# A message-passing layer with segment maximum: the rows selected by TensorE become a stream of 12,800 edges of their own, kept with features in partitions

### Which function is being tuned?

```python
h = relu(layernorm(x))                        # 6250 nodes x 128 features
msgs = h[dst] @ Wd + h[src] @ Ws + edge_weight[:, None] * ww + bm    # 106250 edges, sorted by dst
agg = segment_max(msgs, dst)                  # nodes without edges get 0
out = x + relu(h @ W1a + agg @ W1b + b1) @ W2 + b2
```

### Which lines change?

The first 12,800 edges leave the partitioned stream and become a stream of 25 chunks of 512 consecutive edges. Their selected rows stay transposed (features in partitions, edges along the row): one operation adds the weighted term, one scan with the mask as a row gives the running maximum, TensorE transposes the result, ScalarE copies it, and ScalarE's queue stores it to m. The other 93,696 edges, 732 columns, go through 183 slots in a ring of 7, all gathered. The mask row, the weights and the indices of a chunk are broadcast to all partitions by three DMAs. The selectors have 14 buffers, the selection two PSUM buffers; the selectors of chunk c + 1 are made during pass c. The count takes one matmul for each column instead of two, and is shifted once at the end. The projection groups stand behind chunks 1 to 7, one each, and VectorE adds the bias. The keys of the carry and the adding of b2 move to other places in VectorE's order.

```diff
-SLOTS = 8
+SLOTS = 7
-RING = 7
+CHUNKS = 25
+NB = CHUNKS * EW
+JA = CH - NB // P
+NSLOT = JA // G
+RING = 14
...
+        def load_chunk(queue, c, half):
+            queue.dma_start(src_rows[:, half, :], row_of(src, c)).then_inc(rows_in[half], 16)
+            queue.dma_start(w_rows[:, half, :], row_of(ew, c)).then_inc(rows_in[half], 16)
+            queue.dma_start(keep_rows[:, half, :], row_of(keep_tab, c)).then_inc(rows_in[half], 16)
...
# ScalarE
+            def keep_rows_of(c, half, first=False):
+                act.wait_ge(turned, c + 1)
+                if not first:
+                    act.wait_ge(b_stored[1 - half], 16 * ((c + 1) // 2))
+                nc.scalar.copy(turned_rows[:, :, :], ps_rows[half]).then_inc(rows_kept, 1)
+                act.wait_ge(rows_kept, c + 1)
+                act.dma_start(m_tab[bass.ds(c * EW, EW), :].rearrange("(j p) f -> p j f", p=P),
+                              turned_rows[:, :, :]).then_inc(b_stored[half], 16)
...
+            for c in range(CHUNKS + 1):
+                signs(BLOCKS * c, 0, c == 0)
+                signs(BLOCKS * c + 1, 1, c == 0)
+                if c:
+                    keep_rows_of(c - 1, (c - 1) % 2, c == 1)
+                    if c + 1 < CHUNKS:
+                        load_chunk(act, c + 1, (c + 1) % 2)
+                signs(BLOCKS * c + 2, 0)
+                signs(BLOCKS * c + 3, 1)
+                if c < NTG:
+                    turn_h(c)
...
# VectorE
+            split_group(0)
+            hot_code(0, 0, 1)
+            for g in range(NTG):
+                if g + 1 < NTG:
+                    split_group(g + 1)
+                hot_tiles(0, 0, range(g * TG, (g + 1) * TG), True)
...
+            def scan_chunk(c, half, arrivals, first=False):
+                dve.wait_ge(hot_used, (c + 1) * NT)
+                nc.vector.scalar_tensor_tensor(out=w_rows[:, half, :], in0=w_rows[:, half, :], scalar=ww_col[:, 0:1],
+                                               in1=ps_pick[half], op0=ALU.mult, op1=ALU.add).then_inc(msgT_made, 1)
+                if not first:
+                    dve.wait_ge(scanned, c)
+                    if arrivals:
+                        dve.wait_ge(turned, c - 1)
+                dve.wait_ge(msgT_made, c + 1)
+                nc.vector.tensor_tensor_scan(runT[:, half, :], keep_rows[:, half, :], w_rows[:, half, :],
+                                             0.0 if first else runT[:, 1 - half, EW - 1:EW], ALU.min,
+                                             ALU.max).then_inc(scanned, 1)
...
+            def edge_pass(i, half, arrivals, made=True, first=False, turn_p=None, scan=True):
                 for s in range(SLOTS):
+                    edge_slot(i, s, first)
+                    if s == 0 and made:
+                        hot_code(i + 1, 1 - half, arrivals)
+                    if made:
+                        hot_tiles(i + 1, 1 - half, range(s * SLOTS, (s + 1) * SLOTS))
+                    if s == 1 and scan:
+                        scan_chunk(i, half, not (isinstance(i, int) and i < 2), first)
+                    if s == 2 and turn_p is not None:
+                        take_p(turn_p)
+                    if s == 3 and first:
+                        carry_keys()
...
# TensorE
             def sum_signs(b, slot, first=False, final=False):
                 pe.wait_ge(signs_made, (b + 1) * H)
                 for j in range(H):
-                    for side in range(2):
-                        last = nc.tensor.matmul(ps_count[side], a_sign[:, slot, j, 1 - side:P + 1 - side],
-                                                b_sign[:, slot, j, :], start=first and j == 0,
-                                                stop=final and j == H - 1)
+                    last = nc.tensor.matmul(ps_count, a_sign[:, slot, j, :], b_sign[:, slot, j, :],
+                                            start=first and j == 0, stop=final and j == H - 1)
                 last.then_inc(signs_used, 1)
...
+            def chunk(c, half, first=False, p=None):
+                if not (isinstance(c, int) and c < 2):
+                    pe.wait_ge(msgT_made, c - 1)
                 for k in range(BLOCKS):
-                    pick_tiles(i, range(k * QUARTER, min(NT, (k + 1) * QUARTER)))
-                    sum_signs(i * BLOCKS + k, k % 2)
-                turn_picked(i, first)
+                    pick_tiles(c, half, range(k * QUARTER, min(NT, (k + 1) * QUARTER)), first)
+                    if not first:
+                        sum_signs(c * BLOCKS + k, k % 2)
+                    if k == 1 and not first:
+                        turn_chunk(c - 1, 1 - half, isinstance(c, int) and c == 1)
+                if first:
+                    for k in range(BLOCKS):
+                        sum_signs(k, k % 2, k == 0)
+                if p is not None:
+                    p_group(p, isinstance(p, int) and p == 0)
```

More of the change, by code:

```diff
@@ L138, in build @@
         ps_p = ps[:, 0:2, :].rearrange("p b c -> p (b c)")
-        ps_count = [ps[:, 2 + i, 0:NS] for i in range(2)]
-        ps_pick = ps[:, 4, :]
-        ps_rows = ps[:, 5, :].rearrange("p (j f) -> p j f", f=D)
+        ps_count = ps[:, 2, 0:NS]
+        ps_shifted = ps[:, 3, 0:NS]
+        ps_sel = ps[:, 0, 0:NT]
+        ps_pick = [ps[:, 4 + i, :] for i in range(2)]
+        ps_rows = [ps[:, 6 + i, :].rearrange("p (j f) -> p j f", f=D) for i in range(2)]
         ps_cmask = ps[:, 6, 0:P]
@@ L168, in build @@
         src_idx_in = sem("src_idx_in")
-        src_rows_in = [sem(f"src_rows_in{i}") for i in range(2)]
+        rows_in = [sem(f"rows_in{i}") for i in range(2)]
+        keep_b_made = sem("keep_b_made")
+        keep_b_stored = sem("keep_b_stored")
+        before_clear = sem("before_clear")
         code_made = sem("code_made")
@@ L175, in build @@
         hot_used = sem("hot_used")
-        picked_kept = sem("picked_kept")
-        fed_made = sem("fed_made")
+        msgT_made = sem("msgT_made")
+        scanned = sem("scanned")
+        turned = sem("turned")
+        rows_kept = sem("rows_kept")
+        b_stored = [sem(f"b_stored{i}") for i in range(2)]
+        shifted = sem("shifted")
+        carry_from_b = sem("carry_from_b")
         b2_added = sem("b2_added")
@@ L243, in _ @@
                 sp.dma_start(xs[:, g * TG:(g + 1) * TG, :], x_tiles[:, g * TG:(g + 1) * TG, :]).then_inc(x_in[g], 16)
-            sp.dma_start(src_idx[:, :], src_pj).then_inc(src_idx_in, 16)
-            sp.dma_start(dst_sb[:, :], dst_pj).then_inc(edges_in, 16)
-            sp.dma_start(w_sb[:, :], ew.rearrange("(p j) -> p j", p=P)).then_inc(edges_in, 16)
+            sp.dma_start(src_idx[:, :], src_a).then_inc(src_idx_in, 16)
+            sp.dma_start(dst_sb[:, 0:JA], dst_a).then_inc(edges_in, 16)
+            sp.dma_start(dst_sb[:, JA:CH], dst_b).then_inc(edges_in, 16)
+            sp.dma_start(w_sb[:, :], ew_a).then_inc(edges_in, 16)
+            sp.wait_ge(before_clear, 1)
+            with nc.allow_non_contiguous_dma(reason="one entry for each partition"):
+                sp.dma_start(dst_before[0:1, 1:JB], dst[0:JB - 1].rearrange("(a n) -> a n", a=1)).then_inc(edges_in, 16)
+                sp.dma_start(dst_before[1:P, :], dst[JB - 1:NB - 1].rearrange("(p j) -> p j", j=JB)).then_inc(edges_in, 16)
+                sp.wait_ge(ends_clear, 1)
+                sp.dma_start(ends[:, 0:1], dst_a[:, 0:1]).then_inc(ends_in, 16)
+                sp.dma_start(ends[:, 1:2], dst_a[:, JA - 1:JA]).then_inc(ends_in, 16)
+                sp.dma_start(ends[:, 2:3], dst[NB - 1:NE - 1].rearrange("(p j) -> p j", j=JA)[:, 0:1]).then_inc(ends_in, 16)
+                sp.dma_start(ends[0:P - 1, 3:4], dst_a[1:P, 0:1]).then_inc(ends_in, 16)
             def keep_h(g):
@@ L286, in _ @@
[L286 to L291, removed]
+            sp.wait_ge(keep_b_made, 1)
+            sp.dma_start(keep_tab.rearrange("(p j) -> p j", p=P), keep_b[:, :]).then_inc(keep_b_stored, 16)
+            sp.wait_ge(keep_b_stored, 16)
+            load_chunk(sp, 0, 0)
@@ new lines, in _, with store_slot @@
+            with nc.allow_non_contiguous_dma(reason="one entry for each partition"):
+                sp.dma_start(b1_col[:, :], b1.rearrange("(f a) -> f a", a=1)).then_inc(weights_in, 16)
+                sp.dma_start(ww_col[:, :], Wm[2 * D:2 * D + 1, :].rearrange("a f -> f a")).then_inc(weights_in, 16)
+            def store_slot(i, s):
+                sp.wait_ge(edge_step, i * (OPS * SLOTS) + OPS * (s + 1))
+                sp.dma_start(m_rows[:, bass.ds(i * PER_LOOP + s * G, G), :],
+                             runm[:, s, :, :]).then_inc(m_stored[s], 16)
@@ L293, in update_group @@
+            for s in range(SLOTS):
+                store_slot(0, s)
+            with sp.Fori(1, LOOPS) as i:
+                for s in range(SLOTS):
+                    store_slot(i, s)
+            for s in range(REST):
+                store_slot(LOOPS, s)
             def update_group(g, n):
@@ L343, in _ @@
```

(103 more changed lines are left out.)

301 lines of the change are left out of this document (150 added, 151 removed).

### Where does the old version spend its time?

The page is one execution under the profiler, slowest core; times in us unless marked ns, Lnnn a source line. Parts: engine busy times, 40 slices in busy tenths (PEclk is TensorE's granted clock), DMA queues, the critical chain, the costliest instruction groups (busy, mean ns, idle before and its releaser), DMA issues.

```text
span 1166.3 us, 25532 instructions
## 1 busy us (share of the span) xinstructions
PE 1001.1 (86%) x5881; PEld 521.2 (45%) x5977; DVE 855.9 (73%) x3187; ACT 526.1 (45%) x1820; POOL 794.5 (68%) x844
## 2 busy tenths in 40 slices
PE   7158849998998989989899899898998989995487
PEld 6135534443444444444444444443444444442255
DVE  6484007887887878878778787787887878885665
ACT  4321174544445542544436344544345542556522
POOL 7587604777677776777767767677676776775374
PEclk9655559999998989989999899898998989997599
DMA  7423102433333432433333333333333433333133
GB/s 300 136 88 102 45 0 73 126 116 113 113 113 111 124 116 92 122 115 118 109 106 116 116 117 107 108 116 114 109 115 109 121 118 92 115 115 99 60 97 102
DMA packets 65646, 127.73 MB, mean 110 GB/s; under 512 B 17666, under 2 KB 18691, under 8 KB 65555
## 3 DMA queue, kind: packets, MB, share of 16 engines
q1 hardware_dynamic: 38736, 74.96, 18.1%
q0 software_dynamic: 25120, 51.50, 17.4%
q10 hardware_dynamic: 1698, 0.46, 0.2%
HBM read 62.69 MB, written 60.95 MB: 106 GB/s over the span
## 4 chain that ended last, share of the span: by engine, by line
PE 64%; DVE 14%; issue 10%; ACT 4%; DMA 2%; POOL 2%; DVEq 2%; ACTq 0%; POOLq 0%; SPq 0%
PE ps L921 55%; DVE runm L675 4%; DVE gath L667 3%; PE ps L892 3%; PE ps L894 3%; PE ps L912 2%; POOL gath L373 2%; DVE hot L715 2%; ACT a_sign L478 2%; DMA gath<-m_tab,last_i 1%; ACT b_sign L480 1%; DVE code L706 1%; DVEq L667 1%; DVE stats L537 1%; DVE arena L658 1%
## 5 line engine op out<-in xcount | busy, mean ns | idle before, releaser
L355 POOL DMA_INDIRECT gath<-q_tab,src_idx x736 | 726.8, 988 | 313.2 <-issue 208.9
L921 PE MATMUL ps<-hot,arena 128*128 128x512 bf16 x3432 | 784.1, 389 | 42.3 <-DVE hot L715 37.9
L921 PEld LDWEIGHTS ps<-hot,arena 128*128 128x128 bf16 x3528 | 345.0, 100 | 452.6 <-DVE hot L715 43.8
L715 DVE TENSOR_SCALAR hot<-code 128x512 bf16<-128x512 bf16 x1176 | 299.3, 302 | 182.3 <-PE ps L921 173.8
L478 ACT ACTIVATE a_sign<-a_row,minus_a 128x129 bf16<-128x129 f32 x832 | 325.9, 392 | 207.4 <-PE ps L912 205.7
L675 DVE SCALAR_TENSOR_TENSOR runm<-runm,keep,gath 128x128 f32<-128x128 f32 x832 | 287.3, 345 | 23.5
L480 ACT ACTIVATE b_sign<-b_row,minus_b 128x50 bf16<-128x50 f32 x832 | 267.9, 322 | 0.0
L667 DVE SCALAR_TENSOR_TENSOR gath<-ww_b,w_sb,gath 128x128 f32<-128x128 f32 x736 | 238.8, 343 | 36.0 <-issue 30.0
L489 ACT COPY picked<-ps 128x512 f32<-128x512 f32 x24 | 14.0, 585 | 263.9 <-PE ps L921 263.9
L912 PE MATMUL ps<-b_sign,a_sign 128*128 128x50 bf16 x1664 | 61.3, 187 | 28.0 <-ACT b_sign L480 28.0
L912 PEld LDWEIGHTS ps<-b_sign,a_sign 128*128 128x128 bf16 x1664 | 58.8, 98 | 51.8 <-ACT b_sign L480 29.2
(11 more groups left out here) (105 smaller groups left out, 336.9 us busy)
## 6 DMA issues: line engine op xcount, KB each, us to landing
m_tab<-runm SPq DMA_DIRECT2D x208, 256.0 KB, 2.1
gath<-q_tab,src_idx POOLq DMA_INDIRECT x736, 2.6
src_rows<-in_src_by_chunk_dram SPq DMA_DIRECT2D x24, 256.0 KB
xs<-in_x_dram SPq DMA_DIRECT2D x7, 448.0 KB, 7.9
hT<-runm SPq DMA_DIRECT2D x7, 448.0 KB, 2.9
q_tab<-pm SPq DMA_DIRECT2D x7, 448.0 KB, 2.6
out_dram<-xs SPq DMA_DIRECT2D x12, 256.0 KB, 2.0
gath<-m_tab,last_i POOLq DMA_INDIRECT x49, 2.5
```

Of the source, the lines that this page charges most:

```text
L355: pool.indirect_dma_start(gath[:, s, j, :], None, q_tab, bass.IndirectOffsetOnAxis(src_idx[:, k:k + 1], 0)).then_inc(last_gathered[j] if i ...
L715: nc.vector.tensor_scalar(hot[:, t % RING, :], code[:, :], float(t), None, ALU.is_equal).then_inc(hot_made, 1)
L921: last = nc.tensor.matmul(ps_pick, pieces[:, t, k, :], hot[:, t % RING, :], start=t == 0 and k == 0, stop=t == NT - 1 and k == 2)
```

### What were the times without the change?

| | us |
|---|---|
| median time | 1166.1 |
| the profiled execution's own time | 1168.1 |
| its span | 1166.3 |
| TensorE busy | 1001.1 (86%) |
| VectorE busy | 855.9 (73%) |
| ScalarE busy | 526.1 (45%) |
| GpSimd busy | 794.5 (68%) |
| first selection matmul in the chain of waits | 172.74 |
| last ones, start and length | 1055.48, 6.43 |
| share of selection matmuls (line 921) in that chain | 55% |

### Did it help?

Change in run time: -6.8%.

| | before | after |
|---|---|---|
| median time, us | 1166.18 (4 runs, 1161.4 to 1167.21) | 1086.08 (4 runs, 1082.79 to 1087.18) |
| ratio, 95% interval | | 0.9316 [0.9283, 0.9349] |
| first and last selection matmul, us | 172.7, 1061.5 | 48.4, 935.4 |
| last gather from q starts, us | 1068.4 | 1002.4 |
| first gather from m starts, us | 1094.0 | 1008.4 |

A forecast was written before the change was run, and what follows sets the result against it. TensorE was taken to end the chain, GpSimd close behind. Chunk 1 from 105, 24 chunks at 35 us to 945, about 10 for projections, 30 of gathers to 985, and a tail of 85 gave 1070 us, range 1040 to 1108.

The forecast's parts named there:

- TensorE ended the chain and GpSimd was close behind: Middle of the kernel before: two loops take about 75 us on TensorE; GpSimd's gathers need 35.0 us for a loop.
- TensorE's own work for a chunk: Selection after the change: 32.3 + 0.9 + 1.1 us of transposes, 34 us, below GpSimd's 35.0.
- stops for full buffers: GpSimd in the kernel before: stood 90 us, 30 of them while TensorE still did the projection and nothing was gathered.
- two PSUM buffers and fourteen selector buffers bridge VectorE's gap: Steady part: two PSUM buffers and 14 selectors bridge VectorE's gap between its loops, 2.78 us in the kernel before.
- The start: Selection starts at about 55 us instead of 172.7; chunk 0 ends near 95, signs and projection delay chunk 1 to about 105.
- The halved count: TensorE's count matmuls in a chunk: 0.9 us, against 1.8 us for 64 in a loop before.
- VectorE's trade: VectorE in a chunk: eight 128-wide operations traded for two 512-wide ones, staying near 29 us.
- The last gather: End of GpSimd's stream: six slots of four gathers, 30 us, remain after selection; the last starts near 985 instead of 1068.4.
- The tail: Behind the last gather: 85 us instead of 98, with VectorE less behind.
- The other side: Slower case: VectorE waits for late broadcast rows and scan, period 40 us, 1180 us in all; chance of slower 0.04.

### Why was the prediction right, and which of its steps were not?

The forecast was 1070 us, in a range of 1040 to 1108; the time was 1086.1.

**The main cause of the 80 us** is that the loop of selection no longer holds up the gathers, so that GpSimd's gathers, and not TensorE, set the pace. Before, a loop with its 28 gathers took 37.0 us, and GpSimd stood 95 us for full buffers; after, a chunk with its 28 gathers takes 35.2, and GpSimd stood 32. Two parts of the change did this.

The larger part is the order in which VectorE makes the selectors. Before, it made 7 of the 49 behind each of seven slots of edges and none behind the eighth; with the 2.9 us that it stands between its loops it went 8.2 us without one, and TensorE stopped and lost clock. Spreading the same 49 selectors over all eight slots of the kernel before, with nothing else changed, gave 1115.3 us, 51 of the 80. The reverse, packing them behind six of seven slots in the changed kernel with seven selector buffers, cost 44 us; with fourteen it was not tried. The second part is the projection's place: with its halved groups in front again, the changed kernel took 1118.5 us, 32 more. That kernel has all the rest of the change beside the even order and is no faster than the kernel before with even selectors (1115.3). So the stream with its scan, the two PSUM buffers, the fourteen selector buffers, the halved projection and the halved count show no gain of their own while the projection stands in front; the steps from 1166.2 to 1115.3, 1118.5 and 1086.1 us are the whole of the 80.

TensorE does not cease to wait: from 300 to 900 us it waited 29.4 us for selectors before and 27.8 after. After, these waits follow from the gathers, for which VectorE waited 45.5 us in that stretch (before: never), and they do not hold the gathers up. With a quarter of the gathers left out, 1.8 us of them remained.

**That TensorE ended the chain and GpSimd was close behind** was right. Two loops were put at 75 us and took 74; the gathers for one were put at 35.0, and by the trace of after they take 35.7 (1.00 us busy and 0.27 of issue, 28 times). TensorE's own work for a chunk was put at 34 us: with a quarter of the gathers left out, a chunk took 33.6 us against 35.2, and the kernel 1019.0. The gathers are the limit that was foreseen. One reading was low: of the stops for full buffers the forecast put 30 us in the stretch of the projection, and it was one stop of 43.2.

**That two PSUM buffers and fourteen selector buffers bridge VectorE's gap** was the forecast's account of why TensorE's stops would vanish, and it credits the wrong part. The fourteen buffers do bridge the gap where nothing else holds the kernel: with a quarter of the gathers left out, VectorE stood 30.0 us between its loops in 600 us, and TensorE waited 1.8 us for selectors. But with seven buffers the changed kernel took 1083.9 us, no more than with fourteen, so the buffers brought no time. What brought it is that no slot is without selectors any more, which the forecast does not name. Its sum of TensorE's work held, for the wrong reason. The two PSUM buffers were not taken away alone.

**The start** was forecast for 55 us with chunk 1 at 105; it was 48.4 and 91.3. But an early start by itself is worth little: with the kernel before's full projection groups spread over its loops the time was 1145.2 us, and with the even selectors besides 1114.0, hardly less than the 1115.3 of the even selectors alone. A full group among the loops held TensorE for 7 to 9 us and took its clock, where the half group takes 1.65 (the forecast had 2.6). That the halving is what makes the move pay is argued from the two traces, 291 gathers against 311 at 455 us; no run halved the groups of the kernel before alone. The halved count is not the reason, as it is worth 2.5 us; the two PSUM buffers and the lighter work of the stream stay open.

**The halved count** was put at 0.9 us a chunk on TensorE (64 matmuls at 0.41 us for 16 make 1.6 us, and half of that is 0.8), below GpSimd's pace. Doubling it again cost 2.5 us in all, so it was rightly left out of the sum.

**VectorE's trade** was right: eight operations at 0.265 us apart against 0.73 and 1.28 us for the weighted sum and the scan. Its busy time went from 855.9 to 851.7 us, and is 29.0 us a chunk (495.1 in 600 us), as forecast. The Trainium skill, "DVE: opcode table, instruction layouts, handler registers and perf-mode slots", section 6, says that the built-in scan feeds its result back to an earlier stage and runs at half throughput; the trace agrees, with 1.28 us for the scan of 512 beside 0.73 for the weighted sum of the same size.

**The last gather** was forecast for 985 us and started at 1002.4, 17 us late, and the mis-sized term is what GpSimd has left when the selection ends. The forecast put that end at 955 us, with six slots, 24 gathers and 30 us, behind it. It came at 935.4, 20 us earlier, with 51 gathers and 67 us behind it:

```profile
L399 POOL DMA_INDIRECT gath<-q_tab,src_idx x51: 940/945/1905, 935.6 to 1002.4; - x51
```

VectorE still had 14 slots of edges to take then, and GpSimd was about one slot ahead of it, not a ring of seven. GpSimd had made 681 gathers almost without a stop and could not have made many more: at 1.27 us each, 28 of them take 35.7 us where a chunk took 35.2, and the forecast had 35.0. The two errors cancel in part: 20 us early and 37 us more. **The tail** behind the last gather was forecast at 85 us and was 78.5, which gives back 6. In it the last stage is unchanged (72.3 and 72.5 us); the gap before it went from 25.6 to 6.0. That is not only the order of the count: moving the count behind the last edges in the kernel before left 14.0 us of gap and gave 5 us, while the even selectors alone, with the count where it was, left 7.6, as TensorE and the signs were no longer late. That the sum came within 16 us of the time is in part luck: its terms missed by 20, 37 and 6 us with different signs.

**The other side**, 1180 us by late rows, did not come: VectorE waited 6.4 us in all for the broadcast rows, which landed 5.5 to 6.5 us after their issue.

### What carries over to other kernels?

Where one engine feeds another through a ring, look for the longest stretch in which the feeder makes nothing, and set it against what the ring holds; evening out the order cost one line here, and was worth 51 us where all the rest of the change was worth 29. Test each part of a large change by itself in the kernel before, too: there an early start alone gave 21 us, the even order alone 51, and both together 52. Work that moves among the loops of a busy engine can come back there nearly in full: with both edits the selection began 74 us earlier and ended 1 us earlier. A wait that is as long after a change as before can have another cause: follow it to the engine that everything else waits for. When the pace passes to another engine, count what that engine has left at the end, and take its mean (here 1.27 us a gather) and not its fastest rows (1.25).

### What did the runs show of the hardware?

A stop of 3.4 us on TensorE every second loop costs more than itself: 38 matmuls that take 8.36 us took 10.94 behind it in the kernel before, at a mean granted clock of 0.95 over the stretch from 300 to 900 us. With the even selectors, TensorE still stood 19 us of those 600, in shorter pieces, and the clock was 1.00. The length of the stop does not settle it: in the changed kernel, where 38 matmuls take 8.59 us undisturbed, they took 8.59 behind a stop of 3.5 us (at 722 us) and 11.47 behind one of 3.6 (at 507 us).

Fourteen float32 matmuls in a row, seven of 128x128 and seven of one bias row, two passes each, did not hold the full clock although TensorE was not idle between them: pairs of passes 0.41 to 0.42 us apart became pairs 0.72 us apart, from 2 to 5 us after the group began. The fourteen passes of the changed kernel's half group, all 128x128, stayed at the first pace.

VectorE stood 2.8 to 3.5 us at each end of its loop in the kernel before. In the changed kernel it was up to 5.8 us, and with a quarter of the gathers left out, where it was up to 5.5, TensorE waited 1.8 us in 600 for selectors. The Trainium skill, "Runtime: NRT & Kernel Launch", section "Instruction fetch mechanics", says that a taken branch to code outside the two pages held has to fetch it first; the 2.9 us of VectorE at its loop's end agree with that, and no run here varied the length of the loop.
